# Two PSUM banks swapped between the turned normed rows and the router's places, the first layer's query projection cut in two, and half of the masked queries on ScalarE

## The edit

- The turned normed rows of layer 0 go to bank k and the ranks, from which the router's places are made, to bank m; each did the reverse. The wait ahead of layer 0's first scores and the one ahead of layer 1's projections, which name the bank, change as far as the diff shows.
- From the second pass with layer 0 on, PE projects the first half of the query channels ahead of layer 1's turned maxima (`shifts(1)`) and the second half behind them, where both came behind them.
- VectorE masks only the first half of the queries; ScalarE masks the second, with six activations, after it has rounded the turned rows. In the opening pass VectorE still does both. Each half has a semaphore of its own.

```diff
@@ _plan
-    PLAN.append(("m", "norm", 0))
-    PLAN.append(("k", "rank", 2))
+    PLAN.append(("k", "norm", 0))
+    PLAN.append(("m", "rank", 2))
...
-        s_qblk = [sem("s_qblk0")]
+        s_qblk = [sem(f"s_qblk0{c}") for c in range(KC)]
@@ ScalarE
+                def queries_0():
+
+                    act.wait_ge(filled["q"], ps_.use("q", "q", HEAD) + 1)
+                    act.wait_ge(s_qblk[0], ps_.batch[HEAD] + 1)
+                    for h in range(HC):
+                        st = nc.scalar.activation(q_blk[0][0:CP, 1, h, :], ps["q"][0:CP, HW:2 * HW], ACT.Copy,
+                                                  scale=head_mask[:, h:h + 1])
+                    st.then_inc(s_qblk[1], 1)
+                    act.wait_ge(s_qblk[1], ps_.batch[HEAD] + 1)
+                    act.sem_inc(freed["q"], 1)
...
-                    act.wait_ge(filled["m"], ps_.use("m", "norm", 0) + 1)
-                    nc.scalar.activation(in_hi[:], ps["m"][:].rearrange("p (k t) -> p k t", k=2), ACT.Copy).then_inc(s_in_hi, 1)
+                    act.wait_ge(filled["k"], ps_.use("k", "norm", 0) + 1)
+                    nc.scalar.activation(in_hi[:], ps["k"][:].rearrange("p (k t) -> p k t", k=2), ACT.Copy).then_inc(s_in_hi, 1)
                 if HEAD in on and not ps_.opening:
+                    queries_0()
                     group_normed((ps_.batch[HEAD] + 1) % B)
@@ TensorE
+                def half_0(bk, w, c):
+
+                    if c == 0:
+                        take(bk, bk, HEAD)
+                    mm = project_0(ps[bk][0:CP, c * HW:(c + 1) * HW], w[:, :, c * CP:(c + 1) * CP])
+                    if c == KC - 1:
+                        mm.then_inc(filled[bk], 1)
...
-                        pe.wait_ge(s_qblk[0], KC * batch[0] + c + 1)
+                        pe.wait_ge(s_qblk[c], batch[0] + 1)
...
-                    pe.wait_ge(freed["m"], ps_.before["m"])
+                    pe.wait_ge(freed["k"], ps_.before["k"])
...
+                if HEAD in on and not ps_.first:
+                    pe.wait_ge(s_w[0], 16 * 5)
+                    pe.wait_ge(s_in0, batch[HEAD] + 1)
+                    half_0("q", w_q0, 0)
                 if 1 in on:
                     shifts(1)
                 if HEAD in on and not ps_.first:
-                    pe.wait_ge(s_w[0], 16 * 5)
-                    pe.wait_ge(s_in0, batch[HEAD] + 1)
-                    queries_or_keys_0("q", w_q0)
+                    half_0("q", w_q0, 1)
...
-                    turned("m", "norm", normed[0], 0, P)
+                    turned("k", "norm", normed[0], 0, P)
                 if 2 in on:
 
-                    take("k", "rank", 2)
+                    take("m", "rank", 2)
                     pe.wait_ge(s_taken, batch[2] + 1)
...
-                    mm.then_inc(filled["k"], 1)
+                    mm.then_inc(filled["m"], 1)
@@ VectorE
-                def queries_0(c):
...
+                def queries_0():
+
+                    wait_filled("q", "q", HEAD)
+                    for c in range(KC if ps_.opening else 1):
+                        q = ps["q"][0:CP, c * HW:(c + 1) * HW]
+                        nc.vector.tensor_tensor(q_blk[0][0:CP, c], q[:, None, :].to_broadcast([CP, HC, HW]),
+                                                head_mask[:, :, None].to_broadcast([CP, HC, HW]), ALU.mult).then_inc(s_qblk[c], 1)
+                    if ps_.opening:
+                        dve.wait_ge(s_qblk[1], 1)
                         dve.sem_inc(freed["q"], 1)
...
                 if 0 in on:
-                    two_chunks = ps["m"][:].rearrange("p (k t) -> p k t", k=2)
+                    two_chunks = ps["k"][:].rearrange("p (k t) -> p k t", k=2)
                     dve.wait_ge(s_in_hi, batch[0] + 1)
                     nc.vector.scalar_tensor_tensor(in_hi[:, 1, :], in_hi[:, 1, :], rest_sign, two_chunks[:, 1, :],
                                                    ALU.mult, ALU.add).then_inc(s_in_b, 1)
                     nc.vector.tensor_tensor(in_lo[:], two_chunks[:, 0, :], in_hi[:, 0, :],
-                                            ALU.subtract).then_inc(freed["m"], 1)
+                                            ALU.subtract).then_inc(freed["k"], 1)
```

More of the change, by code:

```diff
@@ L873, in project_two @@
                         mm.then_inc(filled[bk], 1)
+                def half_0(bk, w, c):
[4 more added lines that the diff above has]
+                        mm.then_inc(filled[bk], 1)
                 def queries_or_keys_0(bk, w):
[L877 to L880, removed]
+                    half_0(bk, w, 0)
+                    half_0(bk, w, 1)
                 def values(l, taker):
@@ L1136, in run @@
                     pe.wait_ge(s_norm[0], batch[0] + 1)
-                    turned("m", "norm", normed[0], 0, P)
+                    turned("k", "norm", normed[0], 0, P)
                 if 2 in on:
-                    take("k", "rank", 2)
+                    take("m", "rank", 2)
                     pe.wait_ge(s_taken, batch[2] + 1)
                     for t in range(BT):
-                        at = ps["k"][:, t * E:(t + 1) * E]
+                        at = ps["m"][:, t * E:(t + 1) * E]
                         nc.tensor.matmul(at, ones_b[:], before_b[:], start=True, stop=False, skip_group_check=True)
@@ L1472, in router_places @@
                 def router_places():
[L1474 to L1477, removed]
+                    wait_filled("m", "rank", 2)
+                    nc.vector.tensor_tensor(place[:], ps["m"][:, 0:BT * E].rearrange("p (t e) -> p t e", t=BT),
+                                            list_start[:, None, :].to_broadcast([P, BT, E]), ALU.add).then_inc(freed["m"], 1)
+                    dve.wait_ge(freed["m"], ps_.use("m", "rank", 2) + 1)
                     chain(nc.vector.tensor_tensor(place_of[:], taken[:], place[:, :, None, :].to_broadcast([P, BT, TOPK, E]),
@@ L1574, in run @@
                 if HEAD in on and not ps_.first:
-                    queries_0(0)
-                    queries_0(1)
+                    queries_0()
                 if 0 in on:
```

## The program it belongs to

```python
x = x + conv_ref(gn(x))        # layer 0: attention in 8x8 windows, 12 heads of 16, relative-position bias
t = tokens(x)
t = t + attn_ref(ln(t))        # layer 1: attention over the 256 tokens of a batch, 12 heads of 16
t = t + ffn_ref(ln(t))         # layer 2: 8 experts 192 -> 384 -> 192, the 2 best by router, silu gate

# inside layer 0
q, k, v = proj(Wq), proj(Wk), proj(Wv)
attn = einsum('bhwnld,bhwnmd->bhwnlm', q, k) / 4 + rel_pos_bias[:, rel_coords]
o = einsum('bhwnlm,bhwnmd->bhwnld', softmax(attn), v)
```

## Where the time went without the edit

| | before |
|---|---|
| median of 3 runs | 532.23 us (529.93 to 534.2) |
| the profiled execution | 531.46 us, span 529.6 us |
| PE / PEld busy | 441.7 us (83%) / 353.6 us (67%) |
| DVE / ACT / POOL busy | 354.8 us (67%) / 184.2 us (35%) / 175.5 us (33%) |
| mean granted clock | 0.909 |
| share of the chain that ended last: PE, DVE, ACT, issue, DMA | 68%, 10%, 7%, 6%, 5% |
| one full pass, 217.84 to 253.98 us | 36.14 us; PE 33.94, DVE 30.60, ACT 14.40 busy, granted clock 1.00 |

### Its profile

How to read it: one execution, slowest core, us unless ns; L and a number is a source line. 1 busy time by engine, 2 the same in 40 slices (tenths; PEclk the granted TensorE clock), 3 DMA queues, 4 the chain that set the end, 5 groups by cost and what they waited for, 6 DMA issues and landing times.

```text
span 529.6 us, 13624 instructions
## 1 busy us (share of the span) xinstructions
PE 441.7 (83%) x4739; PEld 353.6 (67%) x4739; DVE 354.8 (67%) x958; ACT 184.2 (35%) x392; POOL 175.5 (33%) x158
## 2 busy tenths in 40 slices
PE   4977898998989989999999796640399999999980
PEld 2845666776667667667766574330299999999970
DVE  6776686798888888888888676674055555555540
ACT  4241335244262262443532515810033333333320
POOL 5533001003012022040030220303257777777852
PEclk9998899999999999999999775655599999999995
DMA  7963000000100100000001220010123444444431
GB/s 187 381 218 131 1 2 2 16 22 2 35 0 0 35 0 15 20 0 15 20 2 36 107 90 20 3 35 1 41 41 67 71 71 71 71 71 71 71 50 15
DMA packets 20134, 27.87 MB, mean 53 GB/s; under 512 B 5594, under 2 KB 16314, under 8 KB 19970
## 3 DMA queue, kind: packets, MB, share of 16 engines
q0 software_dynamic: 8560, 9.12, 10.5%
q1 hardware_dynamic: 11106, 15.89, 9.1%
q10 hardware_dynamic: 432, 2.36, 1.2%
HBM read 19.46 MB, written 7.90 MB: 52 GB/s over the span
## 4 chain that ended last, share of the span: by engine, by line
PE 68%; DVE 10%; ACT 7%; issue 6%; DMA 5%; POOL 1%; SPq 0%; POOLq 0%; DVEq 0%; ACTq 0%
PE bank L1192 12%; PE bank L1208 7%; PE bank L863 6%; PE bank L850 6%; PE bank L1037 5%; ACT soft L571 5%; PE bank L923 3%; PE bank L1015 3%; PE bank L937 3%; DVE top L1491 3%; PE bank L955 3%; PE bank L892 3%; PE bank L1201 2%; DMA out<-soft 2%; PE bank L1009 2%
## 5 line engine op out<-in xcount | busy, mean ns | idle before, releaser
L721 POOL TENSOR_TENSOR ln_rstd<-ln_var,half 128x2 f32<-128x2 f32 x16 | 11.3, 709 | 198.6 <-DVE ln_var L1407 190.8
L1491 DVE TENSOR_REDUCE top<-bank 128x2 f32<-128x512 f32 x96 | 61.0, 684 | 14.8 <-PE bank L923 14.7
L762 POOL DMA_INDIRECT out<-soft x39 | 61.6, 1580 | 26.3 <-SPq L495 16.5
L1192 PE MATMUL bank<-arena,tile_lo 128*128 x156 | 61.9, 398 | 1.2 <-DVE tile_lo L1638 1.2
L571 ACT ACTIVATE soft<-bank 128x512 f32<-128x512 f32 x96 | 49.6, 602 | 28.5 <-PE bank L943 28.5
L1638 DVE TENSOR_TENSOR tile_lo<-bank,tile_hi 128x256 fp32r<-128x256 f32 x40 | 17.0, 425 | 61.2 <-ACT tile_hi L658 61.2
L1192 PE MATMUL bank<-arena,tile_hi 128*128 x156 | 53.4, 342 | 0.0
L739 POOL DMA_INDIRECT lists<-entry,place_u x32 | 32.8, 1025 | 62.0 <-DVE place_u L1481 54.7
L755 POOL DMA_INDIRECT soft<-rows,soft x40 | 39.4, 984 | 29.0 <-DVE soft L1632 11.4
L668 ACT ACTIVATE soft<-bank 128x384 f32<-128x384 f32 x39 | 19.2, 492 | 85.2 <-PE bank L1201 85.2
L1208 PE MATMUL bank<-w_d,soft 128*128 x234 | 45.7, 331 | 0.7 <-ACT soft L668 0.7
(11 more groups left out here) (187 smaller groups left out, 934.6 us busy)
## 6 DMA issues: line engine op xcount, KB each, us to landing
w_gu<-in_w_gu SPq DMA_DIRECT2D x5, 768.0 KB, 13.3
w_d<-in_w_d SPq DMA_DIRECT2D x8, 288.0 KB, 4.8
w_gu<-in_w_gu ACTq DMA_DIRECT2D x3, 768.0 KB, 5.9
xt<-in_xt SPq DMA_DIRECT2D x1, 1536.0 KB, 13.1
out<-xt SPq DMA_DIRECT2D x8, 192.0 KB, 2.0
rows<-normed SPq DMA_DIRECT2D x8, 192.0 KB, 2.0
w_gu<-in_xc SPq DMA_DIRECT2D x1, 1344.0 KB, 10.3
w_d<-in_w SPq DMA_DIRECT2D x1, 960.0 KB, 14.1
```

Source lines behind the costliest of these rows:

```text
L762: nc.gpsimd.indirect_dma_start(out, bass.IndirectOffsetOnAxis(ap=row_u[:, j:j + 1], axis=0), y[:, j % 2, :], None, compute_op=ALU.add).the ...
L1192: mm = nc.tensor.matmul(bank[2 * g + s][:, 0:HID], x[:, s, k * P:(k + 1) * P], w.rearrange("p a n -> p (a n)"), start=(n == 0), stop=(n == ...
L1491: nc.vector.tensor_reduce(top[1][:, :, j], ps[r][:].rearrange("p (t m) -> p t m", t=BT), AX.X, ALU.max).then_inc(freed[r], 1)
```

## Measured

Run time went down by 1.1%.

The changed kernel takes 526.52 us in the median (525.25 to 527.96, six runs) against 532.23 us: a ratio of 0.989, with a 95% interval of 0.9866 to 0.9914, so 1.1% faster, and 1.3 us above the 525.2 us that were forecast. The profiled execution has a span of 525.0 us against 529.6 us.

The account below looks back on a forecast made before the run. The prediction took PE's idle time in the passes to bound the kernel. Gains of 6.2 us and 1.5 us less a loss of 0.8 us took 7 us off 532.2, giving 525.2 us, range 521.5 to 529.8.

Parts of the forecast that it names:

- The forecast of the full passes: In each full pass, layer 1's weighted sums start about 1.25 us earlier; five passes give 6.2 us.
- two waits of PE: In a full pass, PE idled 0.51 us for layer 1's maxima and 1.03 us for bank m; both were to go.
- the router's choice had to come earlier too: On VectorE, the ranks' other condition comes about 1.7 us earlier, as one of two masked products leaves that engine.
- the pass without ranks: The pass ahead of the five full ones, which has no ranks, was to gain 1.5 us.
- the chain that ended last: In the passes, it was said to run almost wholly over PE at full granted clock, so PE's idle time counts.
- The split: Half the query projection, about 0.95 us, fills PE's gap before layer 1's maxima; everything behind the second half comes 0.47 us earlier.
- the 0.45 us forecast: Layer 1's turned maxima on PE were to come about 0.45 us later, behind the first half of the query projection.
- The rest of the 1.25 us: Ranks follow the values' copy, which ended at 229.97, or 229.5 with the gain before it; start about 229.56, not 230.81.
- ScalarE's masks: ScalarE's six activations, about 0.33 us each, end near 232.4; the second half is wanted near 233.8.
- The loss in the first pass with layer 0: About 0.8 us lost there, as nothing hides the wait for the low parts, ready at 54.83.
- the tail as a follower: The tail behind the passes was said to follow PE; no size of its own was given.

## Review

### Why the prediction was right in its time, and which of its terms were off

**The main cause: three conditions release the router's ranks on PE, and the change moved all of them earlier.** The ranks need the router's choice from VectorE, the values' copy from ScalarE, and PE itself, which ahead of them turns the normed rows of layer 0. Counted from the start of layer 0's weighted sums, the ranks started after 14.93 us before and after 13.52 us with the change, and the whole pass took 36.15 and 34.82 us, at full granted clock both times. With VectorE still masking both halves the ranks stayed at 14.91 to 14.95 us, whatever else was done: with the bank swap alone, the split alone, or both. With ScalarE masking half, and nothing else, they came at 14.67; with the swap added at 14.15, with the split added at 14.01, with both at 13.52. The parts alone are worth 0.3 us a full pass for the masks and nothing for the two others (36.15 us before; 35.85, 36.20 and 36.16 us), yet together 1.33 us. The best pair, masks and split, gives 1.02 us (35.13). Over the five full passes and the one without ranks the two traces differ by 8.05 us, and that is the gain; the first pass with layer 0 gives part of it back.

**The forecast of the full passes, 1.25 us each, nearly held: 1.33 us.** It was put down to two waits of PE, 0.51 us for the maxima and 1.03 us for bank m, with the ranks then bound by the values' copy. That is what the trace after shows: both waits gone, 0.59 us left ahead of the ranks, released by the values' copy. That the router's choice had to come earlier too was in the forecast, and the runs with both products on VectorE show it to be needed: there the ranks waited 1.38 us for the choice with the bank swap alone. The five full passes gave 6.76 us for 6.2 us forecast, the pass without ranks 1.29 us for 1.5 us. One premise was overstated: the chain that ended last does not run almost wholly over PE. In the full pass before, PE has 27.0 of its 36.2 us, VectorE 3.0 us, ScalarE 2.9 us; the waits of PE that the forecast counted were the right ones all the same.

**The split was sized too small.** The forecast gave it 0.47 us; with the masks and the swap in place it is worth 14.15 - 13.52 = 0.63 us. The first scores behind the projection started 3.77 us after the mark before and 3.15 us after the change (219.65 - 215.88, 217.57 - 214.42). Two readings made most of the difference. The turned maxima moved from 1.67 to 2.03 us behind the mark, so by 0.36 us and not by the 0.45 us forecast; and the second half starts 0.11 us behind them, where the whole projection had started 0.23 us behind them before (217.78 - 217.55).

**The rest of the 1.25 us, 0.78 us, was sized rightly, but part of it was a hidden wait for the router's choice.** The forecast had the ranks follow the values' copy at once, with the swap and the masks in place; these two, with the split left out, brought 14.93 - 14.15 = 0.78 us. Of the 0.78 us that lay between the turned rows and the ranks in the kernel before, 0.29 us were a wait for the choice, which the ranks' row did not carry as a wait. The ranks followed the turned rows after 0.78 us there, and after 0.49 us in both kernels that keep bank m for the turned rows but give ScalarE its masks. VectorE's row before shows the choice ready at 230.66, 0.15 us ahead of the ranks:

```profile
230.49 0.17 DVE L1463 TENSOR_TENSOR taken_b<-taken 128x16 bf16<-128x16 f32 x1
```

That did not hurt the total, since the masks were in the change and brought the choice forward, but it hid that the choice was last in the kernel before.

**ScalarE's masks were sized too small and cost nothing in a full pass.** 0.33 us each were forecast; six took 2.30 us, 0.38 us each, or 0.36 us from one start to the next. The Trainium skill, "ScalarE: Activation LUTs", section "What ACT_TABLE_LOAD costs", gives an activation 186 ns, 93 ns more for each operand that is a column of scalars, and 0.833 ns an element, with some 93 ns of overlap between neighbours; by that, as an estimate, one of 256 elements with a column for the scale takes 0.49 us, and starts follow each other by 0.40 us. The trace agrees in the first, with 0.50 us for one, and lies a little below in the second, with 0.36 us. The masks ended at 230.51 us, and the next pass first wanted them at 232.13 us.

**The loss in the first pass with layer 0 was forecast at 0.8 us and came to 2.3 us.** There is no weighted sum of layer 1 there to hide the low parts of the turned rows, and bank k's next use waits for them. The wait itself was sized rightly: from the start of the values to the next scores it took 57.07 - 53.63 = 3.44 us, against 53.19 - 50.59 = 2.60 us before, 0.84 us more. What the forecast left out is the clock behind the wait. PE's time line after, in that pass:

```profile
57.07 0.34 PE L991 MATMUL bank<-bias_s,ident_b 128*128 128x384 bf16 x1 [1.54 <-DVE arena L1612]
...
59.19 3.85 PE L875 MATMUL bank<-arena 128*128 128x256 f32 x20
```

The clock was granted at 0.69 of full from 57 to 61 us, so that layer 1's first projections took 3.85 us, before 2.63 us at 1.00. The kernel before is no clean measure for the whole pass, as its clock ran otherwise from the opening on, with a low stretch of its own from 60 to 64 us (0.70 granted). The kernel with the split alone is: it came to the first weighted sums at 41.53 us, the changed kernel at 41.64 us, and both started the values 11.97 and 11.99 us later. Its time line from there:

```profile
56.10 0.33 PE L979 MATMUL bank<-bias_s,ident_b 128*128 128x384 bf16 x1
...
58.01 2.62 PE L863 MATMUL bank<-arena 128*128 128x256 f32 x20
```

From weighted sums to weighted sums its pass took 32.35 us and the changed kernel's 34.67 us, 2.32 us more: 0.84 us up to the first scores, for the low parts, 0.21 us in the first three scores (2.12 against 1.91 us, partly a short wait for ScalarE's masks, which was not forecast), and 1.23 us in the projections. With the bank swap alone the pass took 34.68 us, from a start at 41.53 us too, so the swap makes this loss and the masks add nothing to it. Without the swap the masks make one of their own: with the banks as before PE waited 1.80 us there for ScalarE's masks and the projections took 3.98 us at the lower clock. What a repair of this pass would bring was not measured.

**The forecast left out the opening's clock and took the tail as a follower.** Up to the first weighted sums all kernels run the same code, yet these started at 39.71, 39.21 and 39.51 us in three profiles, and at 41.53 to 42.16 us in the five others: two groups some 2 us apart. From 32 to 36 us the clock was granted at 1.00 in the trace before and at 0.50 in the one after. What puts a trace into one group or the other was not found. The two traces happened to fall on different sides, which is 1.93 us of the difference of the spans that no part of the change made. The tail, from the last of the common marks to the experts, was 1.57 us shorter (92.16 against 93.73 us), and the expert stage 1.14 us longer (149.24 against 148.1 us). Neither was traced to a cause; over all eight kernels the tail ranges from 91.09 to 93.73 us and the expert stage from 148.1 to 151.02 us, in no order that follows one part of the change.

**In sum the forecast had 7 us where the medians differ by 5.7 us.** It was made of 6.2 and 1.5 us gained and 0.8 us lost. The same terms measured 6.76 and 1.29 us gained and 2.32 us lost, which makes 5.7 us; so the term that fell short is the first pass with layer 0. That the measured terms add up to just the difference of the medians may be luck, since no run shows what share of the opening and the tail the medians carry.

### What to carry to other kernels

When the piece that a pass turns on waits for several engines, write down for each when its condition is met, counted from one mark, and take the latest. Removing the wait that the profile names brings only the distance to the next condition: here 0 us for two parts alone and 1.33 us for all three. Where a freed wait only comes back as a longer one further on, expect a loss and not a tie, as PE's clock may fall behind it. Read a pipeline's first pass by itself: a wait that full passes hide behind other work stands open there, and the work behind it may run at the lower clock, which cost more here than the wait (1.23 against 0.84 us).

### What the runs showed of the hardware that was not expected

Work moved ahead of an unmoved condition made the kernel slower than leaving it alone: the split alone took 537.48 us and the swap and split 541.17 us, against 532.23 us. In the two traces the loss stands behind longer waits of PE. Behind 1.77 and 1.97 us of waiting ahead of the ranks the granted clock fell from 2.4 to 1.2 GHz, and 48 matmuls took 4.48 us for 2.80 us; over the five full passes that is 3.8 and 5.9 us more than before. With swap and split the first pass with layer 0 lost as much again (38.52 against 32.72 us), behind a wait of 2.63 us for the low parts. The kernel before had waited 1.03 us ahead of the turned rows and then 0.29 us ahead of the ranks, and the swap alone 1.38 us in one piece; in their full passes the clock held at 1.00. It did not fall each time: two of five full passes fell with the split alone and three of five with swap and split, and the others held with the same waits. The Trainium skill, "TensorE: Matmul & The Clock Gate", section "What's actually happening", states that the array's clock gate has two states, 1.2 and 2.4 GHz. The traces agree: from 32 to 36 us, over the same code, the clock was granted at 1.00 in one trace and at 0.50 in the other.

One and the same code reached the same piece at 39.2 to 39.7 us in three traces and at 41.5 to 42.2 us in five. So a difference of 2 us between two single traces of this kernel can be the clock of the opening alone.
